# A two-layer Perceiver kernel with expert mixtures: where the last round's rows of the second mixture are multiplied

## The chip, the cores and the metric

The kernel runs on one core of one Trainium2 chip. A core has TensorE (PE in the profile, with its weight loads as PEld), VectorE (DVE), ScalarE (ACT), GpSimd (POOL) and SyncE (SP), each with an instruction stream of its own; they meet through semaphores. The metric is the device time of one execution in microseconds (us).

## The reference

Two layers work on 512 tokens of 512 numbers. Each has a cross-attention to 8192 context rows, a self-attention and a mixture of eight experts. The last step of the program is the second layer's mixture, added to its own input:

```python
logits = jnp.einsum('btd,de->bte', x, Wg)
probs = jax.nn.softmax(logits, axis=-1)
top_w, top_i = jax.lax.top_k(probs, TOP_K)           # TOP_K = 2 of E = 8
top_w = top_w / (jnp.sum(top_w, axis=-1, keepdims=True) + 1e-08)
...
h = jnp.square(jax.nn.relu(jnp.einsum('td,edh->teh', xt, W1)))   # 512 -> 1024
y = jnp.einsum('teh,ehd->ted', h, W2)                            # 1024 -> 512
out = jnp.einsum('te,ted->td', combine, y)           # weights of the two chosen experts
...
x = x + _L1_ffn_ref(_layernorm(x, axis=-1), L1_ffn_Wg, L1_ffn_W1, L1_ffn_W2)
return x
```

## The kernel before

The function `mixture` is called twice, once in each layer; what concerns us is the second call, whose `result` is the output tensor (`result is not None`) and whose `XTRA` is 0. Its instructions are written by hand, one stream for each engine, so the order in the code is the order on the engine.

Routing gives each token two slots. Slots are packed by expert into rounds of 128 rows; `nr` is the number of rounds in use (12 here, of at most `NR` = 15). `XN` holds the normalised tokens; POOL scatters them into slots of a buffer in main memory (`XS`), and each round loads 128 rows, turns them, and multiplies.

One round on PE (loop over `i`, body under `i < nr`): for each of two halves `k` 16 products with W1 (L1942, each run as two passes), then the transposes of the next round's rows (L1924, left out in the last round), then 8 products with W2 (L1964, 16 passes) into `YB`, bank 6. DVE squares the rectified hidden values in between (L1748, L1750). ACT copies `YB` to `Y` (L1862) and stores it (L1866) to the slot buffer `YS` in main memory, but not in the last round. SP streams the weights of the next round.

The last round is treated apart. The rows of all rounds but the last are fetched back from `YS` by eight indirect transfers of POOL (L1833), two for each quarter `q` of 128 tokens, once the store of the second-last round has landed; DVE multiplies each by its token weight and adds it to `X` (L1737, `add_gathered`). For the last round's rows, DVE has built in round 0 a matrix `SHARE` of 128 tokens by 128 slots for each quarter, with a token's weight where its row lies in the last round (`shares_of_last`). After the loop PE turns the four matrices (L1983) into bank 0, DVE copies them to `SHARES` (L1775), PE multiplies them with `Y` into banks 2 to 5 (L1988), and DVE adds those four to `X` (L1779). SP stores each quarter of `X` as it is ready (L1814). On DVE the eight adds of gathered rows stand ahead of the copy, so the copy can't start before the last of them has been issued; PE's products wait for `shares_copied` and for `output_copied` of the last round.

`hidden` lies in banks 0 to 3, the turned tokens in banks 4 and 5.

Of the kernel before, what the change touches and what calls it, by code (L numbers as in the profile page):

```python
# [10 lines left out]
ALU = mybir.AluOpType  # L11
ACT = mybir.ActivationFunctionType
AX = mybir.AxisListType

P = 128
D = 512
T = 512
NQ = T // P
# [1541 lines left out]
def mixture(nc, m, tag, w1, w2, F, RS, probs, relu2, following=None, result=None):  # L1560
# [8 lines left out]
    shares_turned, shares_copied, last_ready, out_stored = (m.sem(tag + x) for x in ("_share_tr", "_share_in", "_last", "_out"))  # L1569
# [4 lines left out]
    extra_summed, output_copied, extra_output_copied = (m.sem(tag + x) for x in ("_folded", "_yout", "_yextra"))  # L1574
    output_stored, extra_stored = m.sem(tag + "_ystored"), m.sem(tag + "_xstored")
    unstored = 16 if result is not None else 0
    B = to_raise(m, True, {output_stored: unstored})
    BO = B + unstored
    raise_all(nc, m)
    x_added = m.sem(tag + "_xadd")  # L1580
# [29 lines left out]
    Y, YX4, YX = m.PS[:, 0, :], m.PS[:, 1, :], m.PS[0:XTRA, 2, :]  # L1610
    GY = m.ACC[:, :, :, :].rearrange("p a c n -> p (a c) n")
    HOT = m.ACC[:, :, :, :].rearrange("p a c n -> p (a c n)")[:, 0:2 * NQ * RS].rearrange("p (e q n) -> p e q n", e=2, q=NQ)
    SHARE, SHARE1, SHARES = m.PS[:, 2, :], m.PS[:, 3, 0:P], m.PS[:, 1, :]
# [7 lines left out]
    with nc.Block() as block:  # L1621
        @block.vector
        def _(dve):
# [147 lines left out]
                    dve.wait_ge(x_added, 2 * q + 2)  # L1771
                    N.vector(dve, q)
            if result is not None:
                dve.wait_ge(shares_turned, 1)
                v.tensor_copy(SHARES, m.bank[0]).then_inc(shares_copied, 1)  # L1775
                for q in range(NQ):
                    dve.wait_ge(last_ready, q + 1)
                    dve.wait_ge(x_added, 2 * NQ + q)
                    v.tensor_tensor(m.X[:, q, :], m.X[:, q, :], m.bank[2 + q], ALU.add).then_inc(x_added, 1)  # L1779

        @block.sync
        def _(sp):
# [54 lines left out]
        @block.scalar  # L1837
        def _(act):
            act.wait_ge(steps_done, m.mark["exp"])
            if probs:  # L1840
                nc.scalar.activation(LG, LG, ACT.Exp).then_inc(exp_ready, 1)  # L1841
            else:
                nc.scalar.activation(AA, AA, ACT.Exp).then_inc(exp_ready, 1)
            act.wait_ge(steps_done, m.mark["counted"])
            nr = act.value_load(m.CTL[0:1, C_NR:C_NR + 1], min_val=0, max_val=NR)
            with act.Fori(0, NR) as i:
                with act.If(i < nr):
                    if not relu2:
                        for k in range(NF):
                            act.wait_ge(hidden_ready[k], i + 1 + B)  # L1850
                            act.wait_ge(hidden_copied, i * NF + max(0, k - 1) + B)
                            nc.scalar.activation(EX[:, k % 2], hidden[k % 2], ACT.Sigmoid).then_inc(activated, 1)  # L1852
                    with act.If(i + 1 < nr):
                        at = nc.s_assert_within(i, 0, NR - 2, skip_runtime_bounds_check_because="inside If(i + 1 < nr)")
                        act.wait_ge(scattered, 2 * NQ * 16)
                        wait_alone(act, transposed, i + 2 + B)
                        act.dma_start(ROWS, XS[bass.ds(at + 2, 1), 0:P, :].rearrange("a s d -> (a s) d")).then_inc(rows_loaded, 16)
                        if XTRA:
                            act.dma_start(ROWSX, XS[bass.ds(at + 2, 1), P:RS, :].rearrange("a s d -> (a s) d")).then_inc(rows_loaded, 16)
                    act.wait_ge(output_stored, i * 16 + BO)  # L1860
                    act.wait_ge(w2_used[NF - 1], i + 1 + B)
                    nc.scalar.activation(Y, YB, ACT.Copy).then_inc(output_copied, 1)  # L1862
                    wait_alone(act, output_copied, i + 1 + B)

                    def store():
                        act.dma_start(YS[bass.ds(i, 1), 0:P, :].rearrange("a s d -> (a s) d"), Y).then_inc(output_stored, 16)  # L1866

                    if result is None:
                        store()
                    else:  # L1870
                        with act.If(i + 1 < nr):
                            store()
                    if XTRA:
                        wait_alone(act, extra_output_copied, i + 1 + B)
                        act.dma_start(YS[bass.ds(i, 1), P:RS, :].rearrange("a s d -> (a s) d"), YX).then_inc(extra_stored, 16)
            if following:
                act.wait_ge(tokens_copied, nr + B)
                for c in range(DC):
                    act.wait_ge(next_keys, c + 1)
                    nc.scalar.activation(m.KF[:, c, :], m.bank[NEXT[c]], ACT.Identity,  # L1880
                                         bias=m.vec(following.bk)[:, c:c + 1]).then_inc(next_copied, 1)
                    N.root(act, c)
                for q in range(NQ):
                    N.copy(act, q)
                act.wait_ge(next_copied, DC)
                act.wait_ge(N.ready, NQ)

        @block.tensor
        def _(pe):
# [29 lines left out]
            def transposes(i):  # L1919

                pe.wait_ge(rows_loaded, (i - 1) * (32 if XTRA else 16) + B)
                for d in range(DC):
                    out = tokens[:, d // 2, (d % 2) * RS:(d % 2) * RS + RS]
                    last = t.transpose(out[:, 0:P], ROWS[:, d * P:(d + 1) * P], m.ident[:, :])  # L1924
                    if XTRA:
                        last = t.transpose(out[:, P:RS], ROWSX[:, d * P:(d + 1) * P], m.ident[0:XTRA, 0:XTRA])
                last.then_inc(transposed, 1)
# [3 lines left out]
            with pe.Fori(0, NR) as i:  # L1931
                with pe.If(i < nr):

                    pe.wait_ge(tokens_copied, i + 1 + B)
                    for k in range(NF):
                        pe.wait_ge(w1_loaded[k], i * 16 + 16 + B)

                        pe.wait_ge(hidden_copied, i * NF + max(0, k - 1) + B)
                        for f in range(4):
                            out = hidden[k % 2][:, f // 2, (f % 2) * RS:(f % 2) * RS + RS]  # L1940
                            for d in range(DC):
                                last = t.matmul(out, W1[k][:, d, f * P:(f + 1) * P], XE[:, d, :], start=d == 0, stop=d == DC - 1)  # L1942
                        last.then_inc(hidden_ready[k], 1)
                    with pe.If(i < 1):
                        pe.wait_ge(steps_done, m.mark["hot1"])
                        hot_rows(1)
                    with pe.If(i >= 1):
                        with pe.If(i + 1 < nr):
                            transposes(i + 1)

                    pe.wait_ge(output_copied, i + B)
                    if XTRA:
                        pe.wait_ge(extra_output_copied, i + B)
                    for k in range(NF):
                        pe.wait_ge(w2_loaded[k], i * 16 + 16 + B)
                        pe.wait_ge(hidden_copied, i * NF + k + 1 + B)
                        if XTRA:
                            for f in range(4):
                                last = t.matmul(YXB[rows(f), :], HS[:, 4 * k + f, P:RS], W2[k][:, f, :],
                                                start=k == 0, stop=k == NF - 1, skip_group_check=True)  # L1960
                            if k == NF - 1:
                                last.then_inc(extra_ready, 1)
                        for f in range(4):
                            last = t.matmul(YB, HS[:, 4 * k + f, 0:P], W2[k][:, f, :],  # L1964
                                            start=k + f == 0, stop=(k == NF - 1 and f == 3), skip_group_check=True)
                        last.then_inc(w2_used[k], 1)
                    if XTRA:
                        pe.wait_ge(extra_copied, i + 1 + B)
                        t.matmul(YXB[0:XTRA, :], m.fold[:, 0:XTRA], YX4, start=True, stop=True).then_inc(extra_summed, 1)
            if following:  # L1970
# [7 lines left out]
                    last.then_inc(next_keys, 1)  # L1978
                for q in range(NQ):
                    N.turn(pe, q)  # L1980
            if result is not None:
                for q in range(NQ):
                    last = t.transpose(m.bank[0][:, q * P:(q + 1) * P], SHARE[:, q * P:(q + 1) * P], m.ident[:, :])  # L1983
                last.then_inc(shares_turned, 1)
                pe.wait_ge(shares_copied, 1)
                pe.wait_ge(output_copied, nr + B)
                for q in range(NQ):
                    t.matmul(m.bank[2 + q], SHARES[:, q * P:(q + 1) * P], Y, start=True, stop=True).then_inc(last_ready, 1)  # L1988


def build(nc, d, out):
# [149 lines left out]
```

## Time and profile before

| | us |
|---|---|
| median of 3 runs | 1792.8 |
| the runs | 1792.18, 1792.8, 1796.66 |
| the profiled execution | 1800.98 |
| its span, first to last instruction | 1799.2 |
| PE busy in it | 1624.0 (90%) |
| the round that repeats in the second mixture | 14.45 |
| from the end of the last gathered add to the end of the last add of products | 8.1 |

The profile comes from one execution, which took 8.2 us more than the median of the runs. A time below such as 1787.20 counts from the start of the span.

### The profile page before, as it was taken

To read this page: it belongs to the slowest core of one execution; us is meant where nothing else is said; L and a number is where in the kernel's file an instruction comes from. 1 tells how busy PE (TensorE), PEld (TensorE's weight loads), DVE (VectorE), ACT (ScalarE), POOL (GpSimd) and SP (SyncE) were. 2 spreads that over 40 slices of the span, in tenths; PEclk is the share of its full clock that TensorE was granted. 3 is DMA by queue.
4 is the path that set the end of the run, shared out by engine and by line. 5 is a ranking of instruction groups with operands and counts; after the bars stand their busy time and mean duration, and the time that the engine had idled before them with its cause. 6 is when DMAs were issued, how large, how long until landed. Compare 5 with 4: busy or idle time off the path is not lost. (4 is left out here: it accounts for less than half of the span.)

```text
span 1799.2 us, 27779 instructions
## 1 busy us (share of the span) xinstructions
PE 1624.0 (90%) x9406; PEld 741.7 (41%) x9407; DVE 1036.4 (58%) x1672; ACT 521.3 (29%) x778; POOL 96.4 (5%) x82
## 2 busy tenths in 40 slices
PE   4899998999889879999999699997989789969997
PEld 1333333222233356666565233332222234457774
DVE  3587777999756541111111589997979845642223
ACT  1343423777512401111111111113657512300000
POOL 0100001000001010000001300001000001010001
PEclk9899978999989979999999799988999999979998
DMA  3414442111044749666661323223221020049996
GB/s 135 162 62 165 176 163 76 50 49 47 0 119 110 95 198 353 228 240 235 227 230 50 123 81 111 94 88 108 74 61 47 1 82 30 1 194 318 327 325 201
DMA packets 73577, 244.67 MB, mean 136 GB/s; under 512 B 7344, under 2 KB 20544, under 8 KB 53536
## 3 DMA queue, kind: packets, MB, share of 16 engines
q1 hardware_dynamic: 64896, 224.62, 37.3%
q10 hardware_dynamic: 6048, 10.69, 1.6%
q0 software_dynamic: 2560, 8.39, 1.4%
q8 instruction: 47, 0.77, 0.2%
q14 instruction: 26, 0.21, 0.0%
HBM read 218.24 MB, written 35.91 MB: 141 GB/s over the span
## 5 line engine op out<-in xcount | busy, mean ns | idle before, releaser
L1459 ACT ACTIVATE BIG<-banks 128x1024 f32<-128x1024 f32 (+5 forms) x320 | 282.0, 933 | 134.5 <-PE banks L1398 133.8
L1005 DVE CUSTOM_DVE_ANT_0 BIG<-banks,MASK,MX 128x512 bf16<-128x512 f32 (+5 forms) x384 | 229.2, 656 | 66.6 <-issue 38.1
L1942 PE MATMUL banks<-KF,BIG 128*128 128x160 f32 (+1 forms) x1792 | 230.1, 289 | 4.5 <-DVE KF L1698 1.9
L1942 PEld LDWEIGHTS banks<-KF,BIG 128*128 128x128 f32 x1792 | 227.2, 191 | 16.6 <-issue 15.3
L661 PE MATMUL banks<-KF,XN 32*128 32x512 f32 (+4 forms) x1280 | 201.4, 637 | 16.8 <-DVE MX L1005 8.1
L1964 PE MATMUL banks<-BIG,PB 128*128 128x512 f32 x448 | 202.8, 600 | 0.0
L1395 PE MATMUL banks<-XN,KF 32*128 32x512 f32 (+4 forms) x1280 | 172.9, 609 | 28.5 <-issue 9.8
L1509 DVE TENSOR_TENSOR PB<-PB,BIG 128x2048 f32<-128x2048 f32 (+5 forms) x78 | 164.0, 2102 | 30.6 <-ACT BIG L1459 29.4
L998 DVE TENSOR_REDUCE MXW<-banks 128x2 f32<-128x1024 f32 x128 | 150.3, 1216 | 53.0 <-PE banks L672 52.2
L636 PE MATMUL banks<-WV,XNT 128*128 128x512 f32 x320 | 163.0, 630 | 0.0
L1361 PE MATMUL banks<-BIG,V 128*32 128x512 f32 (+4 forms) x1280 | 159.1, 568 | 3.6 <-ACT BIG L1459 2.8
L1964 PEld LDWEIGHTS banks<-BIG,PB 128*128 128x128 f32 x448 | 81.5, 190 | 112.9 <-issue 112.9
L661 PEld LDWEIGHTS banks<-KF,XN 32*128 32x128 f32 x1280 | 61.9, 192 | 155.8 <-DVE MX L1005 73.8
L599 PE MATMUL banks<-CT,WK 128*128 128x512 f32 x224 | 115.6, 646 | 4.5 <-DMA CT<-in_ctx 4.5
L1862 ACT ACTIVATE PS<-banks 128x512 f32<-128x512 f32 x20 | 11.9, 597 | 344.6 <-PE banks L1964 344.6
L1395 PEld LDWEIGHTS banks<-XN,KF 32*128 32x128 f32 x1280 | 51.3, 186 | 144.5 <-ACT BIG L1459 107.6
L1753 DVE TENSOR_TENSOR PB<-V,banks 128x640 f32<-128x640 f32 x32 | 26.2, 821 | 122.8 <-ACT V L1852 122.8
L636 PEld LDWEIGHTS banks<-WV,XNT 128*128 128x128 f32 x320 | 54.8, 192 | 93.0 <-issue 83.4
L1748 DVE TENSOR_SCALAR V<-banks 128x512 f32<-128x512 f32 x24 | 16.6, 691 | 124.9 <-PE banks L1942 117.1
L809 ACT ACTIVATE V<-banks 128x512 f32<-128x512 f32 x40 | 23.9, 597 | 211.2 <-PE banks L636 211.2
L1509 DVE TENSOR_TENSOR PS<-PS,BIG 128x2048 f32<-128x2048 f32 (+5 forms) x39 | 80.5, 2064 | 6.4 <-ACT BIG L1459 5.0
L1509 DVE TENSOR_TENSOR BIG<-BIG 128x2048 f32<-128x2048 f32 (+5 forms) x39 | 80.4, 2061 | 4.0 <-ACT BIG L1459 3.3
(282 smaller groups left out, 1424.9 us busy)
## 6 DMA issues: line engine op xcount, KB each, us to landing
BIG<-in_L0f_w SPq DMA_DIRECT2D x64, 1024.0 KB, 4.7
BIG<-in_L1f_w SPq DMA_DIRECT2D x48, 1024.0 KB, 5.4
BIG<-in_mask_q SPq DMA_DIRECT2D x16, 1024.0 KB, 9.5
CT<-in_ctx SPq DMA_DIRECT2D x9, 1024.0 KB, 4.8
XNT<-in_ctx SPq DMA_DIRECT2D x8, 1024.0 KB, 5.8
k_saved<-KF SPq DMA_DIRECT2D x32, 256.0 KB, 2.6
v_saved<-V SPq DMA_DIRECT2D x24, 256.0 KB, 2.4
KF<-k_saved SPq DMA_DIRECT2D x24, 256.0 KB, 3.4
```

Source lines behind the costliest of these rows:

```text
L599: last = t.matmul(bank, m.WK[:, d, x * P:(x + 1) * P], KSRC[:, d, :], start=d == 0, stop=d == DC - 1)
L636: last = t.matmul(value_bank(kb), VSRC[:, d, kb * P:(kb + 1) * P], m.WV[:, d, :], start=d == 0, stop=d == DC - 1)
L661: last = t.matmul(m.pair[(2 * at + half) % 3][:, e, k0:k1], QF[rows(g), c, q * P:(q + 1) * P], m.KF[rows(g), c, k0:k1], start=True, stop=n ...
L998: v.tensor_reduce(m.MXW[:, H * q + h:H * q + h + 2], pair, AX.X, ALU.max).then_inc(scores_taken, 1)
L1005: last = v.tensor_tensor_reduce(m.JUNK[:, 2 * half + e, k0:k1], pair[:, e, k0:k1], bias, 1.0, mx, ALU.add, ALU.max, mx)
L1361: last = t.matmul(m.bank[6 + c % 2][rows(g), q0:q1], m.V[:, kt[k], HD * h:HD * h + HD], m.PE_[:, s % NP, g, q0:q1], start=k == 0, stop=k = ...
L1395: t.matmul(out(g), m.KF[rows(g), c, ks], m.QF[rows(g), c, q0:q1], start=not biases, stop=False)
L1459: a.activation(m.PE_[:, s % NP, 2 * half:2 * half + 2, q0:q1], m.pair[(2 * s + half) % 3][:, :, q0:q1], ACT.Exp).then_inc(exp_ready, 1)
L1509: v.tensor_tensor(dst, dst, m.PE_[:, s % NP, :, q0:q1], ALU.add).then_inc(sum_taken, 1)
L1753: v.tensor_tensor(out, ex, hidden[k % 2], ALU.mult).then_inc(hidden_copied, 1)
L1942: last = t.matmul(out, W1[k][:, d, f * P:(f + 1) * P], XE[:, d, :], start=d == 0, stop=d == DC - 1)
L1964: last = t.matmul(YB, HS[:, 4 * k + f, 0:P], W2[k][:, f, :], start=k + f == 0, stop=(k == NF - 1 and f == 3), skip_group_check=True)
```

## The change

In the last round (`i + 1 >= nr`) PE turns the four share matrices inside the round, between the products with W1 and those with W2, into bank 5. ACT copies them to `SHARES` there, ahead of its copy of `Y`. PE makes the four products with `Y` inside the round, right after the products with W2, into banks 1 to 4. DVE no longer copies the shares; after the eight gathered adds only the four adds of products are left. The transposes, the products and the copy are the same in size; the copy changes engine.

```diff
@@ DVE, after the rounds
             if result is not None:
-                dve.wait_ge(shares_turned, 1)
-                v.tensor_copy(SHARES, m.bank[0]).then_inc(shares_copied, 1)
                 for q in range(NQ):
                     dve.wait_ge(last_ready, q + 1)
                     dve.wait_ge(x_added, 2 * NQ + q)
-                    v.tensor_tensor(m.X[:, q, :], m.X[:, q, :], m.bank[2 + q], ALU.add).then_inc(x_added, 1)
+                    v.tensor_tensor(m.X[:, q, :], m.X[:, q, :], m.bank[1 + q], ALU.add).then_inc(x_added, 1)
@@ ACT, in the round, ahead of the copy of Y
+                    if result is not None:
+                        with act.If(i + 1 >= nr):
+                            act.wait_ge(shares_turned, 1)
+                            nc.scalar.activation(SHARES, m.bank[5], ACT.Copy).then_inc(shares_copied, 1)
                     act.wait_ge(output_stored, i * 16 + BO)
                     act.wait_ge(w2_used[NF - 1], i + 1 + B)
                     nc.scalar.activation(Y, YB, ACT.Copy).then_inc(output_copied, 1)
@@ PE, in the round, under i >= 1, behind the transposes of the next rows
+                        if result is not None:
+                            with pe.If(i + 1 >= nr):
+                                for q in range(NQ):
+                                    last = t.transpose(m.bank[5][:, q * P:(q + 1) * P], SHARE[:, q * P:(q + 1) * P], m.ident[:, :])
+                                last.then_inc(shares_turned, 1)
@@ PE, in the round, behind the products with W2
+                    if result is not None:
+                        with pe.If(i + 1 >= nr):
+                            pe.wait_ge(shares_copied, 1)
+                            pe.wait_ge(output_copied, i + 1 + B)
+                            for q in range(NQ):
+                                t.matmul(m.bank[1 + q], SHARES[:, q * P:(q + 1) * P], Y, start=True, stop=True).then_inc(last_ready, 1)
@@ PE, after the rounds
-            if result is not None:
-                for q in range(NQ):
-                    last = t.transpose(m.bank[0][:, q * P:(q + 1) * P], SHARE[:, q * P:(q + 1) * P], m.ident[:, :])
-                last.then_inc(shares_turned, 1)
-                pe.wait_ge(shares_copied, 1)
-                pe.wait_ge(output_copied, nr + B)
-                for q in range(NQ):
-                    t.matmul(m.bank[2 + q], SHARES[:, q * P:(q + 1) * P], Y, start=True, stop=True).then_inc(last_ready, 1)
```

On PE, the stream from the end of the branch with the next rows' transposes to the end of the program, before (PS is the tile that holds `SHARE`, `SHARES` and `Y`; PB the hidden values; BIG the weights):

```order
L1948 UNCONDITIONAL_BRANCH
L1951 REGISTER_ALU
L1956 REGISTER_ALU
L1964 MATMUL banks<-BIG,PB 128x512 x4
L1956 REGISTER_ALU
L1964 MATMUL banks<-BIG,PB 128x512 x4
L1932 UNCONDITIONAL_BRANCH
L1931 REGISTER_ALU
L1931 COMPARE_AND_BRANCH
L1983 MATMUL banks<-CON,PS 128x128 x4
L1986 REGISTER_ALU
L1988 MATMUL banks<-PS 128x512 x4
```

The same place on PE in the changed kernel:

```order
L1950 UNCONDITIONAL_BRANCH
L1953 COMPARE_AND_BRANCH
L1955 MATMUL banks<-CON,PS 128x128 x4
L1953 UNCONDITIONAL_BRANCH
L1958 REGISTER_ALU
L1963 REGISTER_ALU
L1971 MATMUL banks<-BIG,PB 128x512 x4
L1963 REGISTER_ALU
L1971 MATMUL banks<-BIG,PB 128x512 x4
L1975 COMPARE_AND_BRANCH
L1979 MATMUL banks<-PS 128x512 x4
L1975 UNCONDITIONAL_BRANCH
```

The transposes moved from behind the loop to ahead of the products with W2, the four products with `Y` from behind the loop into it, and each stands under a branch that every round meets.

On DVE, the end of the program, as a difference from before (ACC holds the gathered rows, GW the token weights):

```order
 L1741 COMPARE_AND_BRANCH
 L1737 SCALAR_TENSOR_TENSOR X<-ACC,GW,X 128x512 x8
-L1775 COPY PS<-banks 128x512
-L1779 TENSOR_TENSOR X<-X,banks 128x512 x4
+L1777 TENSOR_TENSOR X<-X,banks 128x512 x4
 L1621 UNCONDITIONAL_BRANCH
```

The copy is gone; the four adds follow the eight gathered ones directly.

## Rows read from the trace of the kernel before

**Rows 1.** The page's first line.

```profile
span 1799.2 us, 27779 instructions
```

**Rows 2.** Chain that ended last, from 1766: start us, us, what.

```profile
1767.47 0.06 issue
1767.52 0.03 ACTq L1871
1767.56 0.03 issue
...
1767.71 5.40 DMA y_slots<-PS
...
1773.97 0.98 POOL ACC L1833
...
1783.38 3.79 DMA ACC<-y_slots,GSI
...
1787.20 0.75 DVE X L1737
1787.95 0.61 DVE PS L1775
...
1788.69 6.63 PE banks L1988 x8
...
1795.34 0.69 DVE X L1779
```

**Rows 3.** Timeline of the last round: start us, us, engine, instruction [idle before <-releaser].

```profile
1773.77 7.03 PE L1964 MATMUL banks<-BIG,PB 128*128 128x512 f32 x16
1773.97 0.69 DVE L1748 TENSOR_SCALAR V<-banks 128x512 f32<-128x512 f32 x1 [2.16 <-PE banks L1942]
...
1774.69 0.69 DVE L1750 TENSOR_TENSOR PB<-V 128x512 f32<-128x512 f32 x1
...
1780.63 0.60 PE L1983 MATMUL banks<-CON,PS 128*128 128x128 f32 x4
...
1780.83 0.60 ACT L1862 ACTIVATE PS<-banks 128x512 f32<-128x512 f32 x1 [13.41 <-PE banks L1964]
```

**Rows 4.** Timeline of the tail, same columns.

```profile
1787.87 0.68 DVE L1775 COPY PS<-banks 128x512 f32<-128x512 f32 x1
...
1790.79 0.69 DVE L1779 TENSOR_TENSOR X<-X,banks 128x512 f32<-128x512 f32 x1 [2.24 <-PE banks L1988]
...
1791.58 4.87 SPq L1814 DMA_DIRECT2D out<-X  x4
```

**Rows 5.** Windows: stretch, length, engines busy, granted PE clock, DMA share, GB/s.

```profile
1783.30:1784.30 1.00, 0.00 (x0) 0.00 (x0) 0.39 (x1) 0.00 (x0) 0.92 (x1) 1.00 0.78 193
1784.30:1785.30 1.00, 0.00 (x0) 0.00 (x0) 0.75 (x1) 0.00 (x0) 0.21 (x1) 0.53 0.63 197
...
1788.30:1789.30 1.00, 0.61 (x1) 0.50 (x2) 0.25 (x1) 0.00 (x0) 0.00 (x0) 0.50 0.00 0
```

**Rows 6.** Chain, one of the rounds that repeat.

```profile
1716.13 0.44 PE banks L1924 x4
1716.57 6.87 PE banks L1964 x16
1723.43 7.14 PE banks L1942 x64
```

**Rows 7.** Line L1814, the stores of the output.

```profile
DMA to landing us min/median/max: 2.0/2.0/2.0
```

**Rows 8.** Timeline of SP: four stores of 256 KB close together, earlier in the program.

```profile
1071.10 0.35 SPq L522 DMA_DIRECT2D v_saved<-V  x1
1071.78 1.64 SPq L518 DMA_DIRECT2D k_saved<-KF  x3
```

**Rows 9.** Line L518 from 1071.5 to 1074, three of those stores.

```profile
DMA to landing us min/median/max: 2.5/2.7/2.7
```

**Rows 10.** Waits from 1600 to 1800: engine, line, releaser, total us, times, longest.

```profile
PE banks L1942 <- issue: 1.4, 3, 0.7
```

**Rows 11.** DMA queues from 1615 to 1765: packets, MB, share.

```profile
q14 instruction: 2, 0.02, 0.0%
```

## The prediction

> **What bounds the kernel now.** The change touches the last stage of the program, so the question is which wait ends last there, and not that PE is busy for most of the span. I read the chain that ended last from its end backwards [rows 2], then the timeline of the same stretch [rows 3, 4], then the granted clock [rows 5]. The reader is to see two things.
>
> First, the chain leaves PE before the last round. It goes from the second-last round's store (5.40 us) to POOL's eight fetches, the first at 1773.97, to the landing of the last one (3.79 us from its start at 1783.38), and to the last gathered add on DVE at 1787.20 [rows 2]. PE meanwhile works on the last round's products with W2 from 1773.77, and ACT copies `Y` at 1780.83 for 0.60 us [rows 3]. So `Y` is there at 1781.43, some 6 us before the last gathered row is added. PE's share products could run in that time, but their left operand `SHARES` comes from a DVE copy that is queued behind the eight gathered adds. That wait is made by the order on DVE, not by data: the transposes themselves ran at 1780.63 [rows 3].
>
> Second, what follows the last gathered add is serial: the copy at 1787.87 (0.68 us), a hand-over to PE, 6.63 us of products from 1788.69, with DVE adding each quarter as it comes, the last at 1795.34 for 0.69 us [rows 2, 4]. From 1787.20 + 0.75 = 1787.95 to 1795.34 + 0.69 = 1796.03 that is 8.08 us. Then comes the last store, with 2.0 us to landing [rows 7].
>
> **The change part by part.** The sum is made in the profiled execution, whose span is 1799.2 us [rows 1]; it took 1800.98 us, 8.2 us more than the median of 1792.8. The tail is the same instructions in each, so I carry the difference in us over to the median.
>
> *The copy and the products leave the tail.* After the last gathered add DVE has four adds left, each waiting for the one before through a semaphore. Two dependent DVE operations of the same size, L1748 and L1750, show the hand-over: 1774.69 − 1773.97 − 0.69 = 0.03 us [rows 3]. So the first add starts at 1787.98 and the last ends at 1787.98 + 4 × 0.69 + 3 × 0.03 = 1790.83. Before it was 1796.03: 5.20 us less, provided that all four products are ready in time.
>
> *Are they ready?* The four transposes now stand ahead of the products with W2. The row of four transposes in a round's chain is 0.44 us [rows 6], so `Y` starts at 1780.83 + 0.44 = 1781.27 and ends at 1781.87; a hand-over to PE as after the old copy (1788.69 − 1787.87 − 0.68 = 0.14 us [rows 2, 4]) puts the first product at about 1782.0. Eight passes at full clock take half of the 16 passes in 6.87 us [rows 6], some 3.4 us, so all are done at 1785.4. At the old tail's half clock they take 6.63 us, and the four are done at about 1783.7, 1785.3, 1787.0 and 1788.7. DVE wants them at 1787.98, 1788.70, 1789.42 and 1790.14. So the products are hidden by the gather at either clock. In the trace the clock still stood at 1.00 two us after PE's last work, and at 0.50 (1.2 of 2.4 GHz) when the old products began [rows 5]; the new ones begin within one us of the products with W2, so I expect the full clock, but nothing hangs on it. The cover that is left is 1790.14 − 1788.7 = 1.4 us at half clock; products later than that cost one us for each us.
>
> *The transposes and the copy inside the round.* The 0.44 us on PE delay `Y`, which is not on the path. The copy on ACT is one operation like `Y`'s, 0.60 us; ACT waits 13.41 us for PE ahead of `Y` [rows 3], so it fits. The new wait for `shares_turned` has only the last `Y` copy queued behind it, and ends near 1774.4, when `Y` is 6 us away. On PE the new waits for `shares_copied` and `output_copied` hold back nothing but the four products and the end of the loop. POOL's fetches keep their release, the store of round 10. Bank 5 and banks 1 to 4 are free by then, since the last round's hidden values and tokens have been read before its products with W2 end. All of this I cost at nothing.
>
> *The stores.* The four stores of a quarter each came (4.87 − 0.35) / 3 = 1.51 us apart, where 0.35 is what one issue takes [rows 4, 8], and landed in 2.0 us [rows 7]. They will now come 0.72 us apart. SP's issue of 0.35 us keeps up. Whether landing does is not shown for them; the nearest rows are four stores of the same size about 0.66 us apart, a v_saved and three k_saved, (1.64 − 0.35) / 2 = 0.65 us within the latter [rows 8], which landed in 2.5 to 2.7 us [rows 9]. So the last store may lose nothing, or up to 2.7 − 2.0 = 0.7 us. Those stores write another buffer, and within the group landing grows by only 0.2 us; as that growth is what the spacing can cause, I take 0.2.
>
> *The branches.* PE meets two more tests in each round, 23 in the 12 rounds as round 0 skips one. PE's rounds repeat at 0.44 + 6.87 + 7.14 = 14.45 us, which is the work itself, with the present branches and register operations all hidden behind queued products [rows 6]. I take zero. Shown in the open, on ACT's way to its store, a branch with the gaps about it took 0.06 + 0.03 + 0.03 = 0.12 us [rows 2]; 23 of them would be 2.8 us, the upper end.
>
> The sum: 5.2 − 0.2 = 5.0 us less, between 4.5 and 5.2 by the stores alone. From 1792.8 that gives **1787.8 us**, 0.28% faster. A measurement of this kernel tells about 0.3%, 5.4 us, from no change; the most that the tail can give is 5.2 us, so on paper this lies just inside "no change".
>
> **The rivals.**
>
> *The branches are not hidden.* 5.0 − 2.8 = 2.2 us less, 1790.6. For it: each test stands between short pieces of work, the first right behind 0.44 us of transposes. Against it: 14.45 us leave no gap in any repeating round, though branches stand at the same places. Chance 0.05. The Trainium skill (Advanced Engine Details and Errata, Control Flow Timing) gives 108 ns for a compare-and-branch; as an estimate from that page 23 of them come to 2.5 us, and the time to 1790.3. By the round's rows the trace does not show such a cost on PE.
>
> *The timed runs' tail was shorter than the profiled one's.* Had PE been at full clock there, the old products would have cost 3.4 and not 6.63 us, and the gain is 5.0 − 3.2 = 1.8 us, 1791.0. Against it: the order of the code leaves PE nothing to do between the transposes and the copy's end, and its clock was down some 4 us before [rows 5]. Chance 0.06.
>
> *Slower: the longer loop has to fetch its instructions again.* The loop on PE gets the transposes, the products and two branches. If each of the 11 rounds after the first then stood still as round 0 does, where PE waited for nothing that the profile shows, 1.4 us in three pieces [rows 10], that is 15.4 us: 1792.8 − 5.0 + 15.4 = 1803.2. It decides the sign from 5.0 / 11 = 0.45 us for each round. Against it: over ten rounds the trace has two packets on an instruction queue [rows 11], and the rounds have no gap [rows 6]. Chance 0.05. The Trainium skill (Runtime: NRT & Kernel Launch, Instruction fetch mechanics) says that a taken branch to a page of code that isn't at hand stalls until it is fetched; the two packets in ten rounds say that the present loop's code is at hand, and only a run of the changed loop can show its own.
>
> *The products come late after all.* If the last of them ends 3 us behind the half-clock estimate, for a wait in the round that I have missed, 1788.7 + 3 − 1790.14 = 1.6 us of the gain is lost, and each further us costs one; as a case, 1789.4. It is also how the change would fail to do what it says: products that still follow the last gathered add. Chance 0.04.
>
> **How the numbers follow.** The forecast has the remaining 0.80. The runs lie 0.6 us apart but for one 4 us above, so a gain of 5.0 us against the bound of 5.4 is decided by scatter: of the 0.80 I give 0.36 to faster by over 0.3%, 0.43 to within 0.3%, 0.01 to slower. The three smaller gains go within 0.3%, and the refetch to slower. Together faster 0.36, same 0.58, slower 0.06. The range reaches from 5.2 us of gain with a run as much under the median as the runs show, and a little more, to the two rivals at 1790.6 and 1791.0 with half a us of scatter: 1786.0 to 1791.5.
>
> **What would show it.** Right: the copy of the shares at about 1774 on ACT, four DVE adds about 0.72 us apart straight behind the last gathered one with no wait for PE, the last product done before 1788.7, rounds still 14.45 us apart, the last store's landing near 2.2 us, and the end of the last add some 2.9 us and not 8.1 us behind that of the last gathered add. Wrong: gaps on PE at the two new branches or a longer round, a DVE wait for PE between the adds, a gather that ends later than before, or stores that queue beyond 0.7 us.

## The result, and the profile after

| | before | changed |
|---|---|---|
| median of 13 runs, us | 1794.51 | 1790.55 |
| lowest and highest, us | 1792.09 to 1797.03 | 1784.65 to 1793.34 |
| profiled execution, its span, us | 1800.98, 1799.2 | 1788.12, 1786.3 |

The ratio of the changed kernel to the one before is 0.9975, with a 95% interval of 0.9965 to 0.9986: 0.25% or 4.5 us faster, between 2.5 and 6.3 us. 1790.55 lies within the stated range, and 0.25% within the 0.3% that the prediction held likeliest. The spans of the two profiles differ by 12.9 us, three times as much; most of that is not the change, as experiment 7 shows.

The chain that ended last in the changed kernel, from the end of the second-last round on (start us, us, what); [rows 2] is the same stretch before:

```profile
1759.67 5.19 DMA y_slots<-PS
...
1765.72 0.97 POOL ACC L1831
...
1775.36 3.86 DMA ACC<-y_slots,GSI
...
1779.24 0.76 DVE X L1737
1780.00 0.03 issue
1780.03 0.02 DVEq L1776
1780.05 0.04 issue
1780.10 0.70 DVE X L1777
1780.80 0.03 issue
1780.82 0.02 DVEq L1776
1780.84 0.04 issue
1780.89 0.70 DVE X L1777
...
1782.47 0.69 DVE X L1777
```

PE is gone from the tail. From the end of the last gathered add (1779.24 + 0.75 = 1779.99) to the end of the last add (1782.47 + 0.69 = 1783.16) it is 3.17 us, where [rows 2] gave 8.08. Between two adds stands an instruction of DVE's queue from line 1776, one of the two waits ahead of each add; the adds come 0.79 us apart.

The timeline of the last round on PE and ACT, which answers to [rows 3] and [rows 4] (start us, us, instruction, idle before and its releaser):

```profile
1765.72 0.60 PE L1955 MATMUL banks<-CON,PS 128*128 128x128 f32 x4
...
1766.36 0.60 ACT L1861 ACTIVATE PS<-banks 128x512 f32<-128x512 f32 x1 [6.98 <-PE banks L1955]
...
1773.23 0.60 ACT L1864 ACTIVATE PS<-banks 128x512 f32<-128x512 f32 x1 [6.27 <-PE banks L1971]
...
1773.97 3.67 PE L1979 MATMUL banks<-PS 128*128 128x512 f32 x8 [0.78 <-ACT PS L1864]
...
1780.10 3.06 DVE L1777 TENSOR_TENSOR X<-X,banks 128x512 f32<-128x512 f32 x4
1780.88 2.70 SPq L1812 DMA_DIRECT2D out<-X  x4
```

The shares are copied 7 us before `Y`. The products run from 1773.97 to 1777.64 while rows are still being fetched; the last is done 1782.47 − 1777.64 = 4.8 us before DVE wants it. They ran at full clock, by the window over them (length, engines busy, granted clock, DMA share, GB/s; the old ones began at 0.50 [rows 5]):

```profile
1773.90:1777.70 3.80, 3.67 (x8) 1.44 (x8) 1.84 (x3) 0.00 (x0) 2.33 (x2) 1.00 0.70 192
```

Line L1812, the stores, which are now 0.79 us apart ([rows 7] had 2.0 throughout):

```profile
DMA to landing us min/median/max: 2.0/2.1/2.1
```

### The profile page after: what moved, and what is told of

Its sections match the earlier page's. It is cut to its first block and busy times, and to the rows that moved or that the text cites. A ratio compares the mean times of both kernels' runs of the same rounds, so it can differ in the third digit from the quotient of the medians.

```text
span 1786.3 us, 27803 instructions
## 1 busy us (share of the span) xinstructions
PE 1612.3 (90%) x9395; PEld 738.9 (41%) x9407; DVE 1037.8 (58%) x1671; ACT 522.1 (29%) x779; POOL 96.4 (5%) x82
```

## Experiments

The stages ahead of the tail scatter by several us from one execution to the next, so two measures are used: the ratio of timed runs, and, from each profile, the stretch from the start of the first fetch to the end of the last add. It is 1796.03 − 1773.97 = 22.06 us before and 1783.16 − 1765.72 = 17.44 us after.

**1. The copy on ACT, nothing inside the round.**

```diff
-                dve.wait_ge(shares_turned, 1)
-                v.tensor_copy(SHARES, m.bank[0]).then_inc(shares_copied, 1)
 # ACT, behind its loop
+            if result is not None:
+                act.wait_ge(shares_turned, 1)
+                nc.scalar.activation(SHARES, m.bank[0], ACT.Copy).then_inc(shares_copied, 1)
```

> The kernel before, with one move: ACT and not DVE copies the turned shares, after its loop; transposes and products stay behind the loop on PE, no branch is added to a round. Theory (the wait is made by the order on DVE alone): the share products run during the gather, at about 1782 to 1786 on the scale of the profile of before; after the last gathered add only four DVE adds follow, about 3.2 us instead of 8.1; 4.9 us faster than before, the same time as the changed kernel within 0.1%. Rival (the place inside the round matters, since the copy on ACT or the products come late behind the loop): DVE waits for PE between the last four adds and less than 3 us is gained. Rival (the branches in the round cost the changed kernel up to 2.8 us): this one is faster than the changed kernel by 1 to 3 us.

Measured: ratio 0.9981 (0.9971 to 0.9991), 3.4 us faster than before where 4.9 was expected, which the interval of 1.6 to 5.2 us still holds; the stretch is 17.34 us. The copy comes 1.75 us behind `Y`, the products at 1778.55, and still no add waits for PE:

```profile
1777.82 0.60 ACT L1876 ACTIVATE PS<-banks 128x512 f32<-128x512 f32 x1 [1.75 <-issue]
...
1778.55 3.70 PE L1989 MATMUL banks<-PS 128*128 128x512 f32 x8 [2.67 <-ACT PS L1876]
...
1782.85 3.06 DVE L1777 TENSOR_TENSOR X<-X,banks 128x512 f32<-128x512 f32 x4
```

The intervals of this and of the changed kernel overlap, and the stretches agree within 0.1 us. Taking the copy off DVE is enough; the place inside the round is not needed for it. This kernel has no new test in its rounds and is not faster than the changed one, which speaks against a cost of the new branches.

**2. The copy on DVE, ahead of the gathered adds.**

```diff
+            if result is not None:
+                dve.wait_ge(shares_turned, 1)
+                v.tensor_copy(SHARES, m.bank[0]).then_inc(shares_copied, 1)
             for q in range(NQ):
                 add_gathered(q)
```

The same two lines behind the gathered adds are removed.

> The kernel before, with one move: DVE copies the shares ahead of the eight gathered adds instead of behind them. Theory: the copy is released when the transposes end, some 3.8 us after the first gathered row landed, so the first three or four gathered adds queue up behind it and are made one after the other at about 0.8 us; the last one ends some 0.4 us later than in before relative to the first fetch, and four adds follow: 4.3 to 4.6 us faster than before. Rival (the copy has to leave DVE for the gain): the queue behind it isn't worked off before the last row lands, and less than 2.5 us is left.

Measured: ratio 0.9977 (0.9968 to 0.9986), 4.1 us faster; the stretch is 17.81 us, 4.25 less than before, a little under the 4.3 to 4.6 expected. All eight gathered adds, not three or four, queue behind the copy and are made in one go:

```profile
1779.84 0.69 DVE L1770 COPY PS<-banks 128x512 f32<-128x512 f32 x1 [5.89 <-PE banks L1984]
...
1780.45 6.81 DVE L1737 SCALAR_TENSOR_TENSOR X<-ACC,GW,X 128x512 f32<-128x512 f32 x8
...
1787.36 3.06 DVE L1780 TENSOR_TENSOR X<-X,banks 128x512 f32<-128x512 f32 x4
```

So it was the order on DVE: two lines moved within one engine's stream give most of the gain.

**3. The old order with PE kept busy.**

```diff
                 last.then_inc(shares_turned, 1)
+                for q in range(7):
+                    t.matmul(m.bank[1], m.ident[:, :], m.XN[:, q % NQ, :], start=True, stop=True)
                 pe.wait_ge(shares_copied, 1)
```

> The kernel before, with seven more products (128 columns of the identity with 128x512 numbers, result not used) on PE between the transposes of the shares and the wait for their copy, so that PE does not idle during the gather. Theory: the old tail's products ran at half clock because PE had idled; now they run at 2.4 GHz, 3.5 us instead of 6.6, and the time falls by about 3 us against before. That would be most of the gain of the change without hiding a thing. Rival (in the timed runs the old tail was at full clock anyway): no change against before. Rival (the added products or the clock change something else): the products stay at 0.85 us a pass.

Measured: ratio 0.9991 (0.998 to 1.0002), which can't tell the 3 us expected (0.9983) from no change; the profile is clearer. The same eight passes took 3.69 us and not 6.63 [rows 2]:

```profile
1782.18 0.68 DVE L1775 COPY PS<-banks 128x512 f32<-128x512 f32 x1
1783.00 3.69 PE L1990 MATMUL banks<-PS 128*128 128x512 f32 x8 [1.65 <-DVE PS L1775]
```

The tail behind the last gathered add is 5.16 us, 2.9 less than in the first profile of before and 2.25 less than in the second (experiment 7). So 2.3 to 2.9 us of the old tail came with the half clock after PE's idling. Once the products are hidden the clock matters no more: the next experiment hides 7.1 us of them, more than the 6.63 at half clock.

**4 and 5. How much cover the products have.** Extra sets of the four products stand ahead of the set that counts, one or two of them:

```diff
+                            for q in range(1 * NQ):
+                                t.matmul(m.bank[1 + q % NQ], SHARES[:, (q % NQ) * P:(q % NQ + 1) * P], Y, start=True, stop=True)
```

> The changed kernel with the four share products made twice on PE (the first set only as load), so the set that counts ends 3.5 us later. Theory (in the changed kernel the last product is done 4.8 us before DVE wants it): still no wait of DVE for PE between the last four adds; from the end of the last gathered add to the end of the last add 3.2 us, as in the changed kernel. Rival (the products are close to the path): that stretch grows by 1 us or more.

> The changed kernel with the four share products made three times on PE (two sets only as load), 6.9 us later. Theory: the cover is now spent; DVE waits about 1.8 us for the first product, then adds at the products' pace of 0.87 us; from the end of the last gathered add to the end of the last add 5.2 us instead of 3.2. Rival (something other than the products' readiness lets the last adds start): no change.

Measured in one profile each. With one extra set PE is busy with products from 1774.28 to 1781.38, and the tail behind the last gathered add is 3.17 us, as in the changed kernel:

```profile
1777.78 3.60 PE L1981 MATMUL banks<-PS 128*128 128x512 f32 x8
...
1780.57 3.06 DVE L1777 TENSOR_TENSOR X<-X,banks 128x512 f32<-128x512 f32 x4
```

With two it is 5.11 us, and DVE waits for PE:

```profile
1783.43 3.60 PE L1981 MATMUL banks<-PS 128*128 128x512 f32 x8
1784.49 0.69 DVE L1777 TENSOR_TENSOR X<-X,banks 128x512 f32<-128x512 f32 x1 [1.85 <-PE banks L1981]
...
1785.35 0.69 DVE L1777 TENSOR_TENSOR X<-X,banks 128x512 f32<-128x512 f32 x1 [0.17 <-PE banks L1981]
```

The cover is as long as the rows of the changed kernel say: some 1.8 us of waiting and 5.2 us of tail were expected.

**6, 8 and 9. What tests on PE cost.** Eight, four or two tests that are never true, ahead of the products with W2:

```diff
+                    if result is not None:
+                        for n in range(8):
+                            with pe.If(i + 1 >= nr + 1):
+                                pe.wait_ge(output_copied, B)
```

> The changed kernel with eight further tests that are never true on PE in each round of the second mixture, between the transposes and the products with W2. Theory (the tests run behind queued products): the repeating round stays at 14.45 us and the time at that of the changed kernel. Rival (a test shows with 0.12 us): 8 x 0.12 = about 1 us more in each of 12 rounds, 11.5 us slower. In between: some tests are hidden, and the round grows by less.

> The changed kernel with two further tests on PE in each round of the second mixture, at the place where eight made the round 1.13 us longer. Each of the eight took 0.20 us in its trace, 1.61 us together, so some 0.5 to 0.7 us of them was hidden. Theory (a fixed lead of PE's instruction stream covers the first tests): 0.40 us more is hidden, the round stays at 14.45 us. Rival (nothing is hidden, each test shows with 1.13 / 8 = 0.14 us): the round takes 14.73 us.

> The changed kernel with four further tests on PE in each round, 0.80 us together. Theory (a fixed lead of 0.5 to 0.7 us): the round grows by 0.1 to 0.3 us, to 14.55 to 14.75 us. Rival (each test shows with 0.14 us): it grows by 0.57 us, to 15.02 us.

With eight the kernel is slower than before, ratio 1.0053 (1.0036 to 1.007), some 14 us slower than the changed kernel by the two ratios. Its line L1960, the tests (duration in ns, least, median, most), and a round in its chain:

```profile
L1960 PEldq COMPARE_BRANCH  x96: 201/201/218, 1608.7 to 1781.9; - x96
```

```profile
1656.42 0.44 PE banks L1926 x4
1656.86 0.87 issue
1657.74 7.13 PE banks L1975 x16
1664.87 7.14 PE banks L1944 x64
```

A test that jumps takes 0.20 us on PE; eight are 1.61 us, of which 0.87 to 0.92 stands open, and the W2 products take 7.13 instead of 6.87 us. The round is 15.58 us. With two the round is unchanged, with four it grows to between 14.50 and 14.55, the low end of the 14.55 to 14.75 expected or below it; a round of each, one profile each, the one with two first:

```profile
1707.91 0.44 PE banks L1926 x4
1708.35 6.87 PE banks L1975 x16
1715.21 7.14 PE banks L1944 x64
```

```profile
1694.99 0.43 PE banks L1926 x4
1695.42 6.92 PE banks L1975 x16
1702.35 7.15 PE banks L1944 x64
```

As an estimate, 1.61 − 0.87 = 0.74 us of the eight and 0.80 − 0.05 to 0.10 = 0.70 to 0.75 us of the four are covered, so some 0.7 us at this place beyond what the changed kernel uses. It fits that PE's instruction stream runs so far ahead of its products, which no row shows directly; inside that a test is free, beyond it one costs its 0.2 us and more: from four to eight the round grows by some 1.05 us, 0.26 for each. My first theory, that eight would hide, fell. The changed kernel's own tests take as long and are hidden, the first of them:

```profile
L1953 PEldq COMPARE_BRANCH  x11: 78/215/215, 1620.0 to 1764.5; - x11
```

The Trainium skill (Advanced Engine Details and Errata, Control Flow Timing) gives 108 ns for a compare-and-branch; on PE here one that jumps took 0.20 to 0.22 us, and the measurement decides.

**7. The kernel before, a second profile.**

> The kernel before, unchanged, for a second profile. Theory: from the end of the last gathered add to the end of the last add 8.1 us again, with the products at half clock; and the stops of PE in round 0 (1.4 us in three pieces) belong to that one execution and are gone, so that the spans of two profiles of the same kernel differ by several us ahead of the tail. Rival: the stops are there again, and the changed kernel, which has none, gained by their going.

Its span is 1792.3 us, 6.9 less than in the first profile of the same kernel, and round 0 has none of the stops of [rows 10]. Its tail behind the last gathered add is 7.41 us and not the 8.1 expected, as the clock rose earlier within the products (granted clock 0.99 over their last 1.4 us, 0.77 over the last 1.3 in the first profile); the stretch from the first fetch is 21.88 us:

```profile
1782.49 5.94 PE L1988 MATMUL banks<-PS 128*128 128x512 f32 x8 [7.65 <-DVE PS L1775]
```

So the stops were that one execution's. Against the two profiles of before the stretch of the changed kernel, 17.44 and 17.45 us in its two, is 4.4 to 4.6 us shorter, which is the timed 4.5.

**10 and 11. The changed kernel again, and with another order of DVE's last adds.** The latter takes the product adds between the gathered ones, in the order g0 to g4, p0, g5, p1, g6, p2, g7, p3 (g a gathered row, p a quarter's product add), each waiting for the add before; it was run twice.

```diff
+                for n, (what, j) in enumerate(LAST_ADDS):
+                    dve.wait_ge(last_ready, j + 1) if what == "p" else dve.wait_ge(gathered[j], 16)
+                    if n:
+                        dve.wait_ge(x_added, n)
...
-                    wait_alone(sp, x_added, 2 * NQ + q + 1)
+                    wait_alone(sp, x_added, LAST_ADDS.index(("p", q)) + 1)
```

> The changed kernel, with another order of DVE's last adds: product adds of quarters 0, 1 and 2 stand between gathered adds 4, 5, 6 and 7, only the add of quarter 3 follows the last gathered one; the first three stores leave earlier. Theory (the tail is now the four adds in a row, and DVE idles 0.7 us between gathered adds): gathered add 7 starts some 0.6 us later than its row lands, then one add; the end of the last add comes 1.5 to 2.0 us earlier relative to the last landing, so 1.5 to 2.0 us faster than the changed kernel and about 6.5 us faster than before. Rival (the stores or the gather set the end): no gain.

> The changed kernel again, for a second interval and a second profile. Theory: 4.0 to 5.0 us faster than before, ratio 0.9972 to 0.9978; the tail behind the last gathered add is 3.2 us, the products at full clock. Rival (a part of the first result was scatter of the stages ahead of the tail): the ratio is nearer to 1 than 0.9985.

> The changed kernel with the product adds between the gathered adds again, beside the changed kernel on the same chip. Theory: 1.4 to 1.9 us faster than the changed kernel, ratio to before 0.9962 to 0.9970. Rival (the first result was lucky): no difference from the changed kernel.

The changed kernel again: ratio 0.9972 (0.9959 to 0.9985), stretch 17.45 us. The other order: 0.9957 (0.9946 to 0.9969), 7.7 us faster than before where some 6.5 was expected, and 0.9962 (0.995 to 0.9975); stretches 15.99 and 15.58 us. From its first profile:

```profile
1784.93 0.75 DVE L1788 SCALAR_TENSOR_TENSOR X<-ACC,GW,X 128x512 f32<-128x512 f32 x1
1785.78 0.69 DVE L1785 TENSOR_TENSOR X<-X,banks 128x512 f32<-128x512 f32 x1
1786.81 0.75 DVE L1788 SCALAR_TENSOR_TENSOR X<-ACC,GW,X 128x512 f32<-128x512 f32 x1 [0.34 <-DMA ACC<-y_slots,GSI]
1787.66 0.69 DVE L1785 TENSOR_TENSOR X<-X,banks 128x512 f32<-128x512 f32 x1
```

Only one product add is left behind the last gathered row. The stretches are 1.5 to 1.9 us shorter than the changed kernel's; the timed ratios point the same way by 0.1 to 0.2%, but their intervals overlap those of the changed kernel, so the gain is shown in the profiles and not yet in the timed runs.

## Why the prediction was right, and where its terms were off

**What bounds the tail.** Right: the wait was made by the order on DVE. Experiments 1 and 2 remove it in two other ways and get nearly the same gain, 3.4 and 4.1 us.

**The four adds.** Mis-sized: 2.88 us were forecast for the stretch behind the last gathered add, 3.17 were measured. The hand-over was taken from two DVE operations with one wait between them, 0.03 us; these adds have two waits, one of them an instruction of its own, and the hand-over is 0.10 us. The gathered adds of experiment 2, also with two waits, show the same 0.10. No run takes one of the waits away, so that the second wait is the reason is argued from these rows.

**The products' cover.** Right: 1.4 us was the case at half clock; at the full clock that was expected the prediction's own figures give 1790.14 − 1785.4 = 4.7 us, and 4.8 was measured. Experiment 5 spends it.

**Transposes and copy in the round.** Free, as forecast: the rounds repeat at 14.45 us in the changed kernel, and ACT's copy ended 6.3 us ahead of `Y`'s start. Experiment 1 shows that they need not be there.

**The stores.** 0.2 us were taken for landing, 0.1 was measured; the bound of 0.7 was far off.

**The branches.** Zero was right, but the upper bound was priced from the wrong row. A branch on ACT gave 0.12 us; the tests of PE itself take 0.20 us and more when they jump, so 23 of them, all but one at each place a jump, could have cost some 4.6 us and eaten the gain. The trace of before has the price in PE's own branches, as at the loop's line (duration in ns, least, median, most):

```profile
L1931 PEldq COMPARE_BRANCH  x15: 76/209/214, 1615.1 to 1777.8; - x15
```

**The rivals.** No gap at the new branches and no refetch: the rounds of the changed kernel have the length of [rows 6]. By the time alone, 1790.55 lies nearer to the rivals at 1790.6 and 1791.0 than to 1787.8; what sets them aside is the gain. Theirs, 2.2 and 1.8 us, lie below the measured 2.5 to 6.3, so the tail of the timed runs was not at full clock throughout either.

**The numbers.** A gain of 5.0 us was forecast; 4.5 was measured, 5.0 in the repetition (0.28% of the median before). The prediction took the tail as the same in each execution, but the two profiles of before have 8.08 and 7.41 us. Against the 3.17 us of the changed kernel that is 4.9 and 4.2 us, where 5.2 was forecast; that the sum came so close is in part luck in which execution was profiled. The absolute time came out 2.8 us above the forecast mainly because the median before, from three runs, was 1.7 us below that of 13. On the scatter the prediction leaned on three runs, two of them 0.6 us apart; the changed kernel's spread over 8.7 us.

## What to carry to other kernels

Look at what stands in line on an engine ahead of a small copy that another engine waits for: here two DVE lines in the wrong place kept some 6 us of products behind a gather that could hide them, and they began at half clock on top. Price a branch by the rows of the engine that meets it, and ask how far that engine's stream runs ahead at that place; two tests were free here and eight cost 14 us. Where the stages ahead scatter by more than the gain, measure the gain inside the profile from a common event.

## What was not expected

In experiment 2 POOL's eight fetches took 0.946 us each in the median and started within 8.79 us; in the other profiles they took up to 1.35 us, and the last started 9.4 to 9.9 us after the first. Their line there (ns, least, median, most):

```profile
L1834 POOL DMA_INDIRECT ACC<-y_slots,GSI x8: 942/946/970, 1772.6 to 1781.4; - x8
```

DVE makes no gathered adds there until the seventh fetch, which suggests that its work slows POOL's. The timelines bear it out. Two fetches of the changed kernel, each with the gathered add that was under way when it started:

```profile
1769.46 0.75 DVE L1737 SCALAR_TENSOR_TENSOR X<-ACC,GW,X 128x512 f32<-128x512 f32 x1 [2.12 <-DMA ACC<-y_slots,GSI]
1769.74 1.30 POOL L1831 DMA_INDIRECT ACC<-y_slots,GSI  x1 [0.30 <-issue]
...
1773.49 0.75 DVE L1737 SCALAR_TENSOR_TENSOR X<-ACC,GW,X 128x512 f32<-128x512 f32 x1 [0.72 <-DMA ACC<-y_slots,GSI]
1773.89 1.17 POOL L1831 DMA_INDIRECT ACC<-y_slots,GSI  x1 [0.31 <-issue]
```

The fetches end 0.83 and 0.82 us after the adds do. It is so in all the profiles here, but for one fetch: where 0.15 us or more is left of a gathered add, or of the squaring in L1750, when a fetch starts, the fetch ends 0.81 to 0.85 us after that operation. One that starts beside a DVE operation that reads a bank, as the copy in experiment 2, takes 0.95 to 0.98 us, as one does that starts beside none. The exception is the eighth fetch of experiment 2: it started 0.08 us after an add and took 0.94 us, and there the add took longer, 0.82 and not 0.75 us:

```profile
1781.32 0.82 DVE X L1737
```

By these rows the two engines hold each other up, and the last fetch of the changed kernel starts 9.64 − 8.79 = 0.85 us later for it; no run tests it alone. The quicker fetches did not help experiment 2, whose gathered adds run one behind the other from the end of the copy: the last starts 13.9 us after the first fetch, and with a last fetch at 9.9 and some 3.8 us to landing its row would have been there at 13.7.
